# Mixing attention in a vision tower: turn each image whole, split it in channel rows, and skip the masked quarter of the scores

## The chip, the cores and the metric

The kernel runs on one core of one Trainium2 chip. The metric is device microseconds of one execution. Measured before the change: 1089.76 us, the median of three runs (1089.47 to 1090.37). All arithmetic that matters here is float32, or float32r ("fp32r" in the rows). In this program a float32 product is two matmul instructions and a float32r product is one, for which values are split into a high and a low part.

## The reference

Five stages follow each other on an array of 32 images, 128 positions (L) and 192 channels (D): a depthwise convolution with a pointwise product, normalisation and ReLU; an attention of 12 heads that this document calls mixing; a feed-forward with class experts; a second attention; a second feed-forward. The change is in mixing, which the kernel computes in one phase with the convolution. For an image with normalised rows `xn`, and for each head:

```python
Q = xn[:, None, :, :] * W_qk[None, :, None, :]            # one vector of 192 weights per head
attn = einsum("bhse,bhte->bhst", Q, Q) / sqrt(192)
attn = softmax(where(causal, attn, -inf), axis=-1)
Vv = xn[:, None] - mean(wte, axis=0)
out = einsum("bhst,bhte->bhse", attn, Vv) * (1 / (position + 1))
out = out.transpose(...).reshape(b, s, 12 * 192) @ W_o.T
```

The mask is causal: query s sees keys t up to s. For the queries 0 to 63 the keys 64 to 127 are all masked, which is a quarter of the scores.

## The kernel before

Five instruction streams are written by hand for the five engines, with semaphores between them. The mixing phase walks over the images with one `step(k, ...)` per image and engine; what a stream holds is executed in that order. The value side is reordered: since all heads share `xn`, the kernel first forms `g = xn @ W_o` for all heads at once (128 x 2304, `value_products`, lines 629 to 638), and then sums `probs_t` times `g` over the heads in one PSUM bank (`attend`, line 643).

TensorE's step for image k, in order: `scores(k)` (lines 614 and 617), `transpose_probs(k-1)` (626), `pointwise(k+2)` (583, 584), `transpose_xn(k+1)` (595, 603), `value_products(k)` (637, 638), `attend(k-1)` (643).

- Scores: the channels are 128 + 64. Three banks of `s_ps` hold four heads each (128 queries x 4 heads x 128 keys). Line 614 multiplies the first 128 channels (K=128, 512 columns), line 617 the last 64, with two of the banks on different halves of the rows.
- Value products: five pieces of 512 columns (the last has 256) go through three PSUM banks `ring`, in the order of banks 1, 2, 0, 1, 2. Each piece is five float32r products with K=128: high times high, high times low and low times high, with the 64 last channels stacked. ScalarE copies each piece from PSUM to `g` (`take_g`, line 524), and that copy frees the bank.
- Turning the image: `xn` is split into high and low parts before it is transposed. ScalarE makes the high part (498, 499), VectorE the low part (`low_part`, 351, 353), TensorE turns three float32r blocks into a bank (595) and, with four products by the identity, the sum of the parts into `o_ps` (603); VectorE copies the first (`take_xs`, 359), ScalarE the second (`take_xt`, 504).

ScalarE's step for image k is the following, which the prediction uses (the rest is `exps(k, q, 2)` after the second piece, the other pieces, ReLU and the next high part):

```python
take_probs_t(k - 1)      # three copies of 512 columns, line 510
exps(k, q, 0)            # four exponentials, line 516
take_xt(k + 1, 1 - q)    # line 504
exps(k, q, 1)
take_g(k, q, 0)          # line 524
```

VectorE's step adds the finished attention to `h` (383), does three pieces of a later convolution (315, for images up to 27) between the row maxima of the three banks (371, with the mask added), copies `xs` (359), does both normalisations of image k+2 with help from GpSimd's powers (254, 258), scales `ys` (363), takes the inverse sums (377, 379) and makes the low part. GpSimd also multiplies the probabilities by the inverse sums (268), scales `ys_half` (262) and accumulates the word table by DMA (250).

Before step 0 the weights `W_o` are loaded in four transfers, split into high and low parts by ScalarE (566), VectorE (444) and GpSimd (294). After step 31 the sums of `W_o` over the heads (452) and the mean of the word table make one correction (`fix`) that VectorE and GpSimd subtract from all images (456, 300).

## Time and profile before

| what | value |
|---|---|
| median of three runs | 1089.76 us |
| profiled execution | 1092.5 us, of which the span is 1090.7 us |
| TensorE busy | 1003.3 us (92%), 7940 matmul instructions |
| VectorE busy | 847.3 us (78%) |
| ScalarE busy | 596.9 us (55%) |
| GpSimd busy | 358.8 us (33%) |
| mean granted TensorE clock | 0.972 |

The span runs from the first to the last instruction; the profiled execution's time is 1.8 us longer. Matmuls are pipelined and their ends are modelled, so that durations in the rows overlap: the cost of one in a stream is the distance between starts. "PEld" rows are weight loads. In brackets stands the idle time before an instruction and what ended it.

### The profile page before, as it was taken

How to read it: one execution, taken by the hardware profiler on the slowest of the kernel's cores; microseconds unless marked ns; L12 is line 12 of the kernel's file. 1: busy time of each engine (PE TensorE's matmuls, PEld its weight loads, DVE VectorE, ACT ScalarE, POOL GpSimd, SP SyncE). 2: the span in 40 equal slices, each digit the busy share in tenths (PEclk: the TensorE clock that was granted, in tenths of full speed). 3: DMA queues.
4: the chain of work that ended last, by engine and by line, in shares of the span. 5: the costliest groups of instructions: out<-in, count | busy, mean ns of one | idle time of the engine just before them, and what ended most of it. 6: DMA issues, size and time to landing. Idle time of an engine off the chain costs nothing. (4 is left out here: it accounts for less than half of the span.)

```text
span 1090.7 us, 21455 instructions
## 1 busy us (share of the span) xinstructions
PE 1003.3 (92%) x7940; PEld 844.7 (77%) x7940; DVE 847.3 (78%) x2313; ACT 596.9 (55%) x1794; POOL 358.8 (33%) x280
## 2 busy tenths in 40 slices
PE   1499999999999999999995899997899999879998
PEld 1368778777777777787774789997788888779998
DVE  7688888888888888887788876683677777478884
ACT  1456556556556466465452556553555666455654
POOL 2364464565555554444324212211111111011110
PEclk9699999999999999999997899998899999989999
DMA  7965546446446454000001800000100000000000
GB/s 174 221 121 113 97 78 117 90 85 116 83 92 116 74 101 87 1 1 1 1 1 10 239 2 1 2 5 18 52 2 3 2 3 2 2 8 23 29 31 29
DMA packets 25298, 60.92 MB, mean 56 GB/s; under 512 B 3446, under 2 KB 16363, under 8 KB 24812
## 3 DMA queue, kind: packets, MB, share of 16 engines
q0 software_dynamic: 7056, 38.54, 18.5%
q1 hardware_dynamic: 18140, 21.02, 7.9%
q8 instruction: 64, 1.05, 0.4%
q14 instruction: 38, 0.31, 0.1%
HBM read 56.11 MB, written 3.15 MB: 54 GB/s over the span
## 5 line engine op out<-in xcount | busy, mean ns | idle before, releaser
L637 PE MATMUL ring<-w,xs 128*128 128x512 f32 (+1 forms) x640 | 165.9, 381 | 1.0 <-DVE xs L359 0.6
L516 ACT ACTIVATE probs<-s_ps,nmax 128x128 f32<-128x128 f32 x384 | 140.9, 430 | 7.9 <-DVE nmax L371 7.9
L637 PEld LDWEIGHTS ring<-w,xs 128*128 128x128 f32 x640 | 113.0, 191 | 29.2 <-DVE xs L359 7.2
L643 PE MATMUL o_ps<-g,probs_t 128*128 128x192 f32 x768 | 132.8, 330 | 0.9 <-ACT probs_t L510 0.9
L510 ACT ACTIVATE probs_t<-ring 128x512 f32<-128x512 f32 x96 | 50.6, 598 | 147.2 <-PE ring L626 147.2
L643 PEld LDWEIGHTS o_ps<-g,probs_t 128*128 128x128 f32 x768 | 126.8, 193 | 1.3 <-issue 1.3
L1193 PE MATMUL hid_ps_f<-xs_f,w 128*128 128x256 f32 x768 | 121.5, 290 | 6.2 <-DVE xs_f L948 6.2
L1112 ACT ACTIVATE gf_f<-hid_ps_f,b 128x256 f32<-128x256 f32 x192 | 79.7, 466 | 82.3 <-PE hid_ps_f L1195 81.9
L1193 PEld LDWEIGHTS hid_ps_f<-xs_f,w 128*128 128x128 f32 x768 | 108.0, 195 | 6.8 <-issue 3.8
L254 POOL TENSOR_TENSOR rstd<-mv,nhalf 128x1 f32<-128x1 f32 x32 | 55.4, 1732 | 172.6 <-DVE mv L324 172.6
L268 POOL TENSOR_TENSOR probs<-probs,rinv 128x1536 f32<-128x1536 f32 x32 | 88.1, 2753 | 52.2 <-DVE rinv L379 52.2
L516 ACT ACTIVATION_READ_ACCUMULATOR probs<-s_ps,nmax 128x1 f32 x384 | 103.7, 270 | 0.0
L371 DVE CUSTOM_DVE_ANT_0 s_ps<-s_ps,mask 128x128 f32<-128x128 f32 x384 | 98.6, 316 | 5.4 <-PE s_ps L617 5.4
L888 POOL TENSOR_TENSOR rstd_f<-mv_f,nhalf 128x2 f32<-128x2 f32 x32 | 29.3, 915 | 221.1 <-DVE mv_f L931 221.1
L954 DVE TENSOR_TENSOR gl_f<-gf_f,gh_f 128x512 fp32r<-128x512 f32 x96 | 70.6, 746 | 33.6 <-ACT gh_f L1117 31.6
L614 PE MATMUL s_ps<-ys,xt 128*128 128x512 f32 x192 | 89.6, 604 | 3.6 <-POOL ys_half L262 2.7
L1504 ACT ACTIVATE probs_t_a<-bank_a 128x384 f32<-128x384 f32 x128 | 55.6, 489 | 62.5 <-PE bank_a L1565 62.4
L351 DVE SCALAR_TENSOR_TENSOR xn<-hc,rstd,xn 128x192 fp32r<-128x192 f32 x32 | 79.9, 2497 | 12.3 <-ACT xn L499 12.3
L524 ACT ACTIVATE g<-ring 128x512 f32<-128x512 f32 (+1 forms) x160 | 87.9, 617 | 0.5 <-PE ring L638 0.5
L1430 DVE TENSOR_REDUCE nmax_a<-bank_a 128x3 f32<-128x384 f32 x128 | 62.4, 551 | 20.5 <-PE bank_a L1550 20.5
L315 DVE SCALAR_TENSOR_TENSOR conv<-x_pad,taps,conv 96x512 f32<-96x512 f32 (+1 forms) x108 | 73.6, 698 | 4.7 <-ACT conv L531 4.7
L1207 PE MATMUL out_ps_f<-w,gh_f 128*128 128x384 f32 x384 | 72.8, 337 | 3.0 <-DVE h L963 3.0
(190 smaller groups left out, 2156.2 us busy)
## 6 DMA issues: line engine op xcount, KB each, us to landing
wte_acc<-in_wte POOLq DMA_DIRECT2D x49, 768.0 KB, 9.7
cls_a<-in_a SPq DMA_DIRECT2D x10, 576.0 KB, 10.1
out<-h SPq DMA_DIRECT2D x16, 192.0 KB, 2.0
x_pad<-in_x SPq DMA_DIRECT2D x2, 1152.0 KB, 31.1
raw<-in_ffn_w SPq DMA_DIRECT2D x4, 384.0 KB, 7.3
g<-in_w_o SPq DMA_DIRECT2D x1, 1152.0 KB, 9.9
g<-in_w_o SPq DMA_DIRECT2D x2, 576.0 KB, 14.4
probs<-in_w_o SPq DMA_DIRECT2D x1, 1152.0 KB, 21.7
```

The source lines that it names most:

```text
L268: nc.gpsimd.tensor_tensor(probs[:, q], probs[:, q], rinv[:, q, :, None].to_broadcast([L, H, L]), ALU.mult).then_inc(probs_ready, 1)
L315: nc.vector.scalar_tensor_tensor(dst, x_pad[:, c, first:last, t:t + L], taps[:, c, t:t + 1], dst, ALU.mult, ALU.add).then_inc(conv_step, 1)
L351: nc.vector.scalar_tensor_tensor(xn[q][:, D:2 * D], hc[:, q], rstd2[:, q:q + 1], f32(xn[q][:, 0:D]), ALU.mult, ALU.subtract).then_inc(xn_l ...
L371: ins = nc.vector.tensor_tensor_reduce(head, head, mask[:], 1.0, 3e38, ALU.add, ALU.min, nmax[:, q, HG * j + i:HG * j + i + 1])
L516: ins = nc.scalar.activation(probs[:, q, i, :], s_ps[:, j, L * (i % HG):L * (i % HG) + L], ACT.Exp, bias=nmax[:, q, i:i + 1], scale=-1.0, ...
L524: nc.scalar.activation(g[q][:, lo:hi], ring[G_BANK[j]][:, 0:hi - lo], ACT.Copy).then_inc(bank_free[G_BANK[j]], 1)
L614: nc.tensor.matmul(s_ps[:, j, :], xt[q][:, 0, :], ys[:, HG * j:HG * j + HG, :].rearrange("p h l -> p (h l)"), start=True, stop=False)
L637: nc.tensor.matmul(ring[b][:, 0:hi - lo], stack[i], w5[:, i, lo:hi], start=(i == 0), stop=False)
L643: ins = nc.tensor.matmul(o_ps[:, 0:D], probs_t[:, j, :], g[q][:, D * j:D * j + D], start=(j == 0), stop=(j == H - 1))
L1112: ins = nc.scalar.activation(gf[:, c, :], hid_ps[i][:, T2 * (c % 2):T2 * (c % 2) + T2], ACT.Gelu, bias=b1[:, c:c + 1])
L1193: nc.tensor.matmul(bank[:, at:at + T2], w1[:, s, cols], xs[q][:, s % 3, :], start=(s == 0), stop=False)
L1207: nc.tensor.matmul(out_ps[:, i, 0:2 * D], gh[q][:, c, t], w2[:, c].rearrange("f s d -> f (s d)"), start=(c == 0), stop=False, skip_group_c ...
```

## The change

The parts that the diff shows:

- `xn` stays float32 and is turned whole by two float32 transposes into `o_ps` (`transpose_xn`), the last 64 channels twice, so that the second block has them in both halves of the rows. ScalarE copies `o_ps` twice, as float32 (`xt`) and as float32r (`xs_hi`); VectorE subtracts the second from `o_ps` (`low_part`, now `xs_lo`). `take_xs` and the old `low_part` go.
- `W_o` needs three blocks of rows rather than five: high, low, and "ends", which holds the last 64 channels high in one half of the rows and low in the other; which half is which changes with the piece. Three loads replace four, and GpSimd's subtraction goes to VectorE.
- Value products of a piece: one with K=64 (`open_bank`, low part of the last channels) and four with K=128 (`fill_bank`), in the order open 0, open 1, fill 0, fill 1, open 2, open 3, fill 2, fill 3, open 4, fill 4. The pieces of odd number use the other half of the rows, and other columns, than before.
- Scores: products with 64 queries each. Queries 64 to 127 get all keys, queries 0 to 63 only keys 0 to 63; for half of the heads (the last two of each bank) the queries' halves are swapped in PSUM. For K=128 and for K=64 a bank has four products (256, 256, 128 and 128 columns). `s_ps` is cleared once so that the part that is left out is finite for the mask.
- `attend`: the heads that are not swapped first, as before; each swapped head in two products of 64 queries.
- Mask and the factors 1/(position+1) have a swapped version.
- The sum over the heads is made of three blocks of `W_o`, not four.

```diff
-        w5 = sb("w5", [L, 5, GW], F32R)
+        w3 = sb("w3", [L, 3, GW], F32R)
...
-        xn = [sb(f"xn{q}", [L, 2 * D + 2 * L], F32R) for q in range(2)]
-        xs = [sb(f"xs{q}", [L, 3, L], F32R) for q in range(2)]
+        xn = [sb(f"xn{q}", [L, 2 * L]) for q in range(2)]
+        xs_hi = [sb(f"xs_hi{q}", [L, 2, L], F32R) for q in range(2)]
+        xs_lo = [sb(f"xs_lo{q}", [L, 2, L], F32R) for q in range(2)]
...
-        WO_ROWS = ([(0, 128, 0)], [(128, 192, 0), (0, 64, 64)], [(64, 192, 0)])
-        raw = [g[0][:, :], g[1][:, :], probs[:].rearrange("p a h l -> p (a h l)")[:, 0:GW]]
+        WO_ROWS = ([(0, 128, 0)], [(128, 192, 0), (128, 192, 64)])
+        WO_LOADS = 3
+        raw = [g[0][:, :], g[1][:, :]]
...
-        G_COLS = [(j * BANK, min((j + 1) * BANK, GW)) for j in range(5)]
+        ODD = 2 * BANK + 256
+        G_COLS = ((0, BANK), (ODD, ODD + BANK), (BANK, 2 * BANK), (ODD + BANK, GW), (2 * BANK, ODD))
+        HI, LO, ENDS = 0, 1, 2
...
-            pool.wait_ge(w_hi, 2)
-            nc.gpsimd.tensor_tensor(w5[0:64, 4, :], raw[1][0:64], f32(w5[0:64, 1, :]), ALU.subtract).then_inc(w_lo, 1)
...
             def low_part(k, q):
-                dve.wait_ge(xn_hi, 2 * k + 2)
-                nc.vector.scalar_tensor_tensor(xn[q][:, D:2 * D], hc[:, q], rstd2[:, q:q + 1], f32(xn[q][:, 0:D]),
-                                               ALU.mult, ALU.subtract).then_inc(xn_lo, 1)
-                nc.vector.scalar_tensor_tensor(twice(xn[q], 1), hc[:, q, None, L:D].to_broadcast([L, 2, 64]),
-                                               rstd2[:, q:q + 1], f32(twice(xn[q], 0)), ALU.mult,
-                                               ALU.subtract).then_inc(xn_lo, 1)
-
-            def take_xs(k, q):
-                dve.wait_ge(xs_in_bank, k + 1)
-                nc.vector.tensor_copy(xs[q][:].rearrange("p a b -> p (a b)"), ring[0][:, 0:3 * L]).then_inc(bank_free[0], 1)
+                dve.wait_ge(xs_hi_ready, k + 1)
+                nc.vector.tensor_tensor(xs_lo[q][:].rearrange("p c l -> p (c l)"), o_ps[:, 0:2 * L],
+                                        f32(xs_hi[q][:]).rearrange("p c l -> p (c l)"), ALU.subtract).then_inc(xs_lo_ready, 1)
...
                     head = s_ps[:, j, L * i:L * i + L]
-                    ins = nc.vector.tensor_tensor_reduce(head, head, mask[:], 1.0, 3e38, ALU.add, ALU.min,
+                    ins = nc.vector.tensor_tensor_reduce(head, head, mask[:, i // 2, :], 1.0, 3e38, ALU.add, ALU.min,
...
-                if k == 0:
-                    low_part(1, 1)
...
-                    take_xs(k + 1, 1 - q)
+                    low_part(k + 1, 1 - q)
...
+            nc.vector.memset(s_ps[:], 0.0).then_inc(s_cleared, 1)
...
-            nc.vector.tensor_tensor(w5[:, 3, :], raw[0], f32(w5[:, 0, :]), ALU.subtract).then_inc(w_lo, 1)
+            nc.vector.tensor_tensor(w3[:, LO, :], raw[0], f32(w3[:, HI, :]), ALU.subtract).then_inc(w_lo, 1)
+            dve.wait_ge(w_hi, 2)
+            for rows, cols in ((slice(64, 128), slice(0, ODD)), (slice(0, 64), slice(ODD, GW))):
+                nc.vector.tensor_tensor(w3[rows, ENDS, cols], raw[1][rows, cols], f32(w3[rows, ENDS, cols]),
+                                        ALU.subtract).then_inc(w_lo, 1)
...
-                nc.scalar.activation(xn[q][:, 0:D], hc[:, q], ACT.Identity, scale=rstd2[:, q:q + 1]).then_inc(xn_hi, 1)
-                nc.scalar.activation(twice(xn[q], 0), hc[:, q, None, L:D].to_broadcast([L, 2, 64]), ACT.Identity,
-                                     scale=rstd2[:, q:q + 1]).then_inc(xn_hi, 1)
+                nc.scalar.activation(xn[q][:, 0:D], hc[:, q], ACT.Identity, scale=rstd2[:, q:q + 1]).then_inc(xn_ready, 1)
+                nc.scalar.activation(xn[q][:, D:2 * L], hc[:, q, L:D], ACT.Identity,
+                                     scale=rstd2[:, q:q + 1]).then_inc(xn_ready, 1)
...
+                nc.scalar.activation(xs_hi[q][:].rearrange("p c l -> p (c l)"), o_ps[:, 0:2 * L],
+                                     ACT.Copy).then_inc(xs_hi_ready, 1)
...
-            def transpose_xn(k, q, used, back2):
-                pe.wait_ge(xn_lo, 2 * k + 2)
-                wait_bank(0, used)
-                for i in range(3):
-                    ins = nc.tensor.transpose(ring[0][:, L * i:L * i + L].bitcast(F32R), xn[q][:, L * i:L * i + L],
-                                              identr[:])
-                ins.then_inc(xs_in_bank, 1)
+            def transpose_xn(k, q, back2):
+                pe.wait_ge(xn_ready, 2 * k + 2)
                 if back2:
                     pe.wait_ge(h_added, k - 2)
                 for c in range(2):
-                    for part in range(2):
-                        at = (D, L)[c] * part + (0, 2 * D)[c]
-                        ins = nc.tensor.matmul(o_ps[:, L * c:L * c + L], xn[q][:, at:at + L], identr[:],
-                                               start=(c == 0 and part == 0), stop=(c == 1 and part == 1),
-                                               skip_group_check=True)
+                    ins = nc.tensor.transpose(o_ps[:, L * c:L * c + L], xn[q][:, L * c:L * c + L], ident[:])
                 ins.then_inc(xt_in_bank, 1)
 
+            HALF = ((0, 0), (64, 0), (0, HG))
+            LATE, EARLY = slice(64, 128), slice(0, 64)
+
+            def score_block(j, part, x, y, start):
+
+                rows, queries, lo, keys = ((EARLY, LATE, 2, L), (LATE, LATE, 0, L), (EARLY, EARLY, 0, 64),
+                                           (LATE, EARLY, 2, 64))[part]
+                dst = s_ps[rows, j, :].rearrange("p (h l) -> p h l", h=HG)
+                return nc.tensor.matmul(dst[:, lo:lo + 2, 0:keys], x[:, queries], y[:, lo:lo + 2, 0:keys], start=start,
+                                        stop=not start, skip_group_check=True)
+
             def scores(k, q):
+                if k == 0:
+                    pe.wait_ge(s_cleared, 1)
                 pe.wait_ge(ys0_ready, k + 1)
                 pe.wait_ge(ys1_ready, k + 1)
                 for j in range(3):
                     if k > 0:
                         pe.wait_ge(exp_ready, 3 * k - 2 + j)
-                    nc.tensor.matmul(s_ps[:, j, :], xt[q][:, 0, :],
-                                     ys[:, HG * j:HG * j + HG, :].rearrange("p h l -> p (h l)"), start=True, stop=False)
-                for j, (at, lo) in enumerate(((0, 0), (64, 0), (0, HG))):
-                    nc.tensor.matmul(s_ps[:, j, :], xt[q][at:at + 64, 1, :],
-                                     ys_half[at:at + 64, lo:lo + HG, :].rearrange("p h l -> p (h l)"), start=False,
-                                     stop=True).then_inc(s_ready, 1)
+                    for part in range(4):
+                        score_block(j, part, xt[q][:, 0, :], ys[:, HG * j:HG * j + HG, :], True)
+                for banks in ((0, 1), (2,)):
+                    for part in range(4):
+                        for j in banks:
+                            at, lo = HALF[j]
+                            ins = score_block(j, part, xt[q][at:at + 64, 1, :], ys_half[at:at + 64, lo:lo + HG, :], False)
+                            if part == 3:
+                                ins.then_inc(s_ready, 1)
 
             def transpose_probs(k, q, used):
                 pe.wait_ge(probs_ready, k + 1)
@@ -626,45 +618,60 @@
                         ins = nc.tensor.transpose(ring[j][:, L * i:L * i + L], probs[:, q, HG * j + i, :], ident[:])
                     ins.then_inc(pt_in_bank, 1)
 
-            def value_products(k, q, used, start):
-                pe.wait_ge(bank_free[0], start)
-                stack = [xs[q][:, i, :] for i in (0, 1, 2, 0)]
-                for j in range(5):
-                    lo, hi = G_COLS[j]
-                    b = G_BANK[j]
-                    wait_bank(b, used[b] + (1 if j >= 3 else 0))
-                    for i in range(4):
-                        nc.tensor.matmul(ring[b][:, 0:hi - lo], stack[i], w5[:, i, lo:hi], start=(i == 0), stop=False)
-                    nc.tensor.matmul(ring[b][:, 0:hi - lo], xs[q][:, 1, :], w5[:, 4, lo:hi], start=False,
-                                     stop=True).then_inc(g_in_bank, 1)
+            def open_bank(q, j, used):
+                lo, hi = G_COLS[j]
+                at = 64 * (j % 2)
+                wait_bank(G_BANK[j], used)
+                nc.tensor.matmul(ring[G_BANK[j]][:, 0:hi - lo], xs_lo[q][at:at + 64, 1, :], w3[at:at + 64, ENDS, lo:hi],
+                                 start=True, stop=False)
+
+            def fill_bank(q, j):
+                lo, hi = G_COLS[j]
+                dst = ring[G_BANK[j]][:, 0:hi - lo]
+                nc.tensor.matmul(dst, xs_hi[q][:, 0, :], w3[:, HI, lo:hi], start=False, stop=False)
+                nc.tensor.matmul(dst, xs_hi[q][:, 0, :], w3[:, LO, lo:hi], start=False, stop=False)
+                nc.tensor.matmul(dst, xs_lo[q][:, 0, :], w3[:, HI, lo:hi], start=False, stop=False)
+                nc.tensor.matmul(dst, xs_hi[q][:, 1, :], w3[:, ENDS, lo:hi], start=False, stop=True).then_inc(g_in_bank, 1)
+
+            def value_products(k, q, used):
+                pe.wait_ge(xs_lo_ready, k + 1)
+                open_bank(q, 0, used[1])
+                open_bank(q, 1, used[2])
+                fill_bank(q, 0)
+                fill_bank(q, 1)
+                open_bank(q, 2, used[0])
+                open_bank(q, 3, used[1] + 1)
+                fill_bank(q, 2)
+                fill_bank(q, 3)
+                open_bank(q, 4, used[2] + 1)
+                fill_bank(q, 4)
 
             def attend(k, q):
-                for j in range(H):
-                    ins = nc.tensor.matmul(o_ps[:, 0:D], probs_t[:, j, :], g[q][:, D * j:D * j + D], start=(j == 0),
-                                           stop=(j == H - 1))
+                for j in (0, 1, 4, 5, 8, 9):
+                    nc.tensor.matmul(o_ps[:, 0:D], probs_t[:, j, :], g[q][:, D * j:D * j + D], start=(j == 0),
+                                     stop=False, skip_group_check=True)
+                for j in (2, 3, 6, 7, 10, 11):
+                    for rows, queries in ((EARLY, LATE), (LATE, EARLY)):
+                        ins = nc.tensor.matmul(o_ps[rows, 0:D], probs_t[:, j, queries], g[q][:, D * j:D * j + D],
+                                               start=False, stop=(j == H - 1), skip_group_check=True)
                 ins.then_inc(pv_ready, 1)
...
-                        pe.wait_ge(xt_ready, k + 2)
+                        pe.wait_ge(xs_lo_ready, k + 2)
...
+        "mask": np.stack([mask, np.roll(mask, 64, axis=0)], axis=1),
+        "nreg": np.stack([np.roll(count, 64) if i % HG >= 2 else count for i in range(H)], axis=1),
```

## Rows read from the trace of the kernel before

**Rows 1.** Busy time by stretch: us busy (instructions) per engine, then granted clock.
```profile
250.00:300.00 50.00, 50.00 (x256) 37.90 (x255) 43.17 (x135) 29.74 (x114) 26.65 (x18) 1.00 0.51 97
```

**Rows 2.** Waits from 60 to 550 us: total, times, longest.
```profile
PEld ring L637 <- DVE xs L359: 7.0, 25, 1.0
...
DVE s_ps L371 <- PE s_ps L617: 5.4, 4, 1.4
```

**Rows 3.** Timeline of TensorE over one image: start, duration, line, tiles, count.
```profile
254.23 4.07 PE L643 MATMUL o_ps<-g,probs_t 128*128 128x192 f32 x24
...
258.13 2.74 PE L614 MATMUL s_ps<-ys,xt 128*128 128x512 f32 x6
...
260.80 1.98 PE L617 MATMUL s_ps<-ys_half,xt 64*128 64x512 f32 x6
...
262.71 1.53 PE L626 MATMUL ring<-ident,probs 128*128 128x128 f32 x12
...
264.60 0.51 PE L595 MATMUL ring<-identr,xn 128*128 128x128 f32 x3
...
265.41 0.45 PE L637 MATMUL ring<-w,xs 128*128 128x512 f32 x1
```

**Rows 4.** Timeline of TensorE where the shape of the tile changes.
```profile
260.28 0.59 PE L614 MATMUL s_ps<-ys,xt 128*128 128x512 f32 x1
...
262.19 0.59 PE L617 MATMUL s_ps<-ys_half,xt 64*128 64x512 f32 x1
...
805.44 0.86 PE L1576 MATMUL bank_a<-probs_t_a,xp_a 128*32 128x128 f32 x24
```

**Rows 5.** Timeline of ScalarE over the same image.
```profile
263.41 1.57 ACT L510 ACTIVATE probs_t<-ring 128x512 f32<-128x512 f32 x3 [4.23 <-PE ring L626]
...
266.23 0.42 ACT L504 ACTIVATE xt<-o_ps 128x256 f32<-128x256 f32 x1
...
266.49 0.42 ACT L516 ACTIVATE probs<-s_ps,nmax 128x128 f32<-128x128 f32 x1
...
267.86 0.68 ACT L524 ACTIVATE g<-ring 128x512 f32<-128x512 f32 x1
```

**Rows 6.** Timeline near image 30's fourth value bank: ScalarE, weight loads, TensorE.
```profile
549.08 0.67 ACT L524 ACTIVATE g<-ring 128x512 f32<-128x512 f32 x1
...
549.80 0.19 PEld L637 LDWEIGHTS ring<-w,xs 128*128 128x128 f32 x1 [0.44 <-ACT g L524]
...
550.15 0.40 PE L637 MATMUL ring<-w,xs 128*128 128x512 f32 x1
```

**Rows 7.** Timeline of GpSimd and VectorE before the next image's scores.
```profile
258.88 2.75 POOL L268 TENSOR_TENSOR probs<-probs,rinv 128x1536 f32<-128x1536 f32 x1 [0.94 <-DVE rinv L379]
...
259.21 2.64 DVE L351 SCALAR_TENSOR_TENSOR xn<-hc,rstd,xn 128x192 fp32r<-128x192 f32 x1 [0.41 <-ACT xn L499]
```

**Rows 8.** DMA issues: tiles, count, KB each, median us to landing.
```profile
g<-in_w_o SPq DMA_DIRECT2D x2, 576.0 KB, 14.4
...
probs<-in_w_o SPq DMA_DIRECT2D x1, 1152.0 KB, 21.7
```

**Rows 9.** Timeline of the first image: ScalarE, VectorE, TensorE.
```profile
33.47 4.14 ACT L566 ACTIVATE w<-g 128x2304 fp32r<-128x2304 f32 x2 [5.27 <-DMA probs<-in_w_o]
...
35.69 2.56 DVE L444 TENSOR_TENSOR w<-g,w 128x2304 fp32r<-128x2304 f32 x1 [5.56 <-ACT w L566]
...
40.90 6.11 DVE L315 SCALAR_TENSOR_TENSOR conv<-x_pad,taps,conv 96x512 f32<-96x512 f32 x6 [2.65 <-ACT conv L531]
...
63.46 1.53 PE L626 MATMUL ring<-ident,probs 128*128 128x128 f32 x12 [1.02 <-POOL probs L268]
```

**Rows 10.** Timeline of the end of mixing.
```profile
543.93 1.53 PE L626 MATMUL ring<-ident,probs 128*128 128x128 f32 x12
...
568.94 4.09 DVE L452 TENSOR_REDUCE wo_sum<-w 128x192 f32<-128x2304 f32 x1
...
591.98 0.36 DVE L456 TENSOR_TENSOR h<-h,ytmp 128x192 f32<-128x192 f32 x1
```

More of the change, by code:

```diff
@@ L448, in sum_heads @@
             def sum_heads(i):
[L450 to L452 removed]
+                src = f32(w3[:, i, :]).rearrange("p (h d) -> p d h", h=H)
+                nc.vector.tensor_reduce(wo_sum[:, i, :], src, AX.X, ALU.add).then_inc(wo_summed, 1)
             def add_fix(images):
@@ L645, in attend, with step @@
                 ins.then_inc(pv_ready, 1)
-            def step(k, q, ahead2, ahead1, back1, b0, b1, b2, after):
+            def step(k, q, ahead2, ahead1):
+                b0, b1, b2 = (2 * k - 1, 3 * k - 1, 3 * k - 1) if k > 0 else (0, 0, 0)
+                n = 1 if k > 0 else 0
                 scores(k, q)
-                n = 0
-                if back1:
+                if k > 0:
                     transpose_probs(k - 1, 1 - q, (b0, b1, b2))
-                    n = 1
                 if ahead2:
@@ L655, in step @@
                     pointwise(k + 2, q)
-                m = 0
                 if ahead1:
-                    transpose_xn(k + 1, 1 - q, b0 + n, after)
-                    m = 1
-                if isinstance(k, int) and k == 0:
-                    pe.wait_ge(w_lo, 2)
-                    pe.wait_ge(w_pad, 1)
-                value_products(k, q, (b0 + n + m, b1 + n, b2 + n), b0)
-                if back1:
+                    transpose_xn(k + 1, 1 - q, k > 1)
+                if k == 0:
+                    pe.wait_ge(w_lo, 3)
@@ L674, in _ @@
             pe.wait_ge(identr_ready, 1)
-            transpose_xn(0, 0, 0, False)
+            transpose_xn(0, 0, False)
             pointwise(1, 1)
-            step(0, 0, True, True, False, 1, 0, 0, False)
-            step(1, 1, True, True, True, 3, 2, 2, False)
-            for k in range(2, B - 1):
-                step(k, k % 2, k + 2 < B, True, True, 3 * k, 3 * k - 1, 3 * k - 1, True)
+            for k in range(B - 1):
+                step(k, k % 2, k + 2 < B, True)
             scores(31, 1)
-            transpose_probs(30, 0, (93, 92, 92))
-            value_products(31, 1, (94, 93, 93), 93)
+            transpose_probs(30, 0, (61, 92, 92))
+            value_products(31, 1, (62, 93, 93))
             pe.wait_ge(share_set, 1)
@@ L1735 @@
     w_out[GF, 0] = get("L1_attn_b_out")
+    mask = np.triu(np.full((L, L), 1e30, np.float32), 1)
+    count = 1.0 / np.arange(1, L + 1, dtype=np.float32)
     data = {
@@ L1765 @@
         "ident": np.eye(L, dtype=np.float32),
-        "mask": np.triu(np.full((L, L), 1e30, np.float32), 1),
-        "nreg": (1.0 / np.arange(1, L + 1, dtype=np.float32))[:, None].astype(np.float32),
+        "mask": np.stack([mask, np.roll(mask, 64, axis=0)], axis=1),
+        "nreg": np.stack([np.roll(count, 64) if i % HG >= 2 else count for i in range(H)], axis=1),
     }
```

71 lines of the change are left out of this document (29 added, 42 removed).

## Prediction

> **What bounds the kernel now.** I read the page first, then the busy time by stretch, the waits, and the timeline of one image on every engine. All sums below refer to the profiled span of 1090.7 us; that execution took 1092.5, and the median of the runs is 2.7 us below it, so I apply a difference in the span to the median. In a stretch of mixing TensorE is busy all 50 of 50 us at full granted clock, VectorE 43.2 [rows 1]. That does not make TensorE the bound alone: VectorE hardly ever waits for TensorE (4 waits from 60 to 550 us), while TensorE waits a quarter of a microsecond for VectorE's copy `xs` in nearly every image [rows 2]. The two run neck and neck; VectorE is late partly because its low part takes 2.64 us, as it lies inside GpSimd's normalisation and ends with it [rows 7]. The change relieves both. From the transposes of step 1 to those of step 30 go 480.5 us [rows 9, 10], 16.57 us an image; that is the price to compare with.
>
> The reader should follow one image from the transposes of the probabilities (T0 = 262.71) [rows 3]: value products start at T0 + 2.70, heads are summed from T0 + 8.06 (one period of 16.54 after 254.23), scores from T0 + 11.96, scores with the last channels from T0 + 14.63, next transposes at T0 + 16.54.
>
> **Part by part, on TensorE.** Lines 614 and 617 start 2.67 us apart, with 6 instructions between; the last of them starts at 260.28, the next line at 260.80 [rows 3, 4]. One instruction is thus 0.43 us (512 columns), and the change from the full array to 64 rows leaves 0.09 us after the last stream. From 260.80 to the last start of line 617 at 262.19 is 1.39 where three steps of 0.43 would make 1.28: 0.11 us of weight load is exposed. From 262.19 to the transposes is 0.52: 0.09 again. A change of shape costs 0.2 us with 128 weight columns; with 64 columns I take 0.15, half the exposed load (bounds 0.09 and 0.2). The old kernel has two changes in an image, the new one nine: scores to their second half, from there to the transposes, into and out of each of three groups of `open_bank`, and into the half products of `attend`. The Trainium skill says that a change of tiling mode drains TensorE (TensorEngine Tiling (Array Packing), Tiling Modes, Key Properties); the trace agrees, with 0.09 us.
>
> Do products on different columns run side by side? For 32 columns line 1576 shows it: 24 instructions of 128 columns in 0.86 us [rows 4], where 24 times 0.107 (a quarter of 0.43) would be 2.6. For row halves line 617 shows it: six instructions in four times 0.43. I take full overlap for 64 columns, being between the two; the other end is none.
>
> - Turning: 264.60 to 265.41 is 0.81 us for seven products [rows 3]; two float32 transposes like line 626's (twelve in 1.37, 0.11 each) are 0.22. Saves 0.46 after some overlap with the line before (bounds 0.3 and 0.6).
> - Scores, 128 channels: 768 columns a bank in two column halves, 384 side by side, 3 x 0.64; 1.95 and a drain of 0.09 against 2.67. Saves 0.63.
> - Scores, 64 channels: banks 0 and 1 on four tiles at once 0.65, bank 2 on two tiles 0.65; with 0.05 and 0.09 for the changes 1.45 against 1.91. Saves 0.46. Were the four tiles to run two at a time, 2.7.
> - `attend`: 24 starts in 3.90 us (254.23 to 258.13), 0.163 each. Six heads 1.95, six swapped heads as twelve rounds of pairs 1.95, one change: costs 0.15.
> - Value products: 25 before in 5.36 us (T0 + 2.70 to T0 + 8.06), 0.2335 for 512 columns and half of that for 256. After: 16 x 0.2335 + 4 x 0.117 = 4.2 of fills, opens 0.21 + 0.21 + 0.12, six changes 1.2: 5.75. The pairs save a product each and the changes eat it: costs 0.4.
>
> By TensorE alone an image would take 16.54 - 0.46 - 0.63 - 0.46 + 0.15 + 0.4, about 15.6.
>
> **The wait that I expect instead.** `open_bank` 3 needs bank 1 again, so it waits for ScalarE's first copy of `g`, and it now stands before fill 2 on TensorE's queue: fills 2 and 3, the last piece, `attend` and the next scores are queued behind it, and the next transposes wait for all of them. ScalarE's chain from T0 is fixed by its order: transposes arrive at 263.41, three copies, four exponentials, `xt` at 266.23, four exponentials from 266.49, copy of `g` at 267.86 [rows 5], T0 + 5.15. The second copy `xs_hi` is put into this chain and costs what `xt` does, 0.26 (266.23 to 266.49; at most its duration, 0.42): T0 + 5.41. From the start of the copy of `g` to the weight load that waits for it took 0.72 in image 30, the one place where the old order met this wait [rows 6]. So open 3 starts at T0 + 6.13, where TensorE would be there at about T0 + 5.0. The old order wants that bank only at T0 + 6.3 (15 products of 0.2335 and 0.1 of waits after 2.70) and has it at T0 + 5.87: covered. After a wait the load is exposed: 549.80 to 550.15 is 0.35 rather than 0.23 [rows 6].
>
> From there: open 3 0.32; change 0.2; fills 1.87; change 0.2; open 4 0.12; change 0.2; fill 0.47; six heads 1.95; change 0.15; halves 1.95; scores 1.95; change 0.15; second half 1.30; drain 0.09. Sum 10.92, and with 6.13 a period of 17.05, 0.48 longer than 16.57. What is saved before the wait (turning, the first pairs) is swallowed by it. With the changes of shape 0.05 off either way and `xs_hi` at its bounds, 16.8 to 17.4. The Trainium skill warns that tiling speeds up TensorE but not the emptying of PSUM, whose copies may become the limit (TensorEngine Tiling (Array Packing), Performance Considerations); the trace agrees so far as image 30 had such a wait, of 0.44 us.
>
> The other engines are not next. VectorE's 43.2 of 50 are 14.3 us an image; it loses at least the low part's 2.64 and gains a subtraction of 256 columns, about 0.4 like ScalarE's copy. Its first convolution piece will now lie in GpSimd's 2.75 us [rows 7] and end with it, some 2.1 longer: 14.2 at most, in a period of 17. 29 periods: +13.9 us.
>
> **Before and after the steady stretch.** The fourth load of `W_o` had landed at 33.47, when ScalarE's copies start [rows 9], 21.7 us after its issue at about 11.7; the two half-sized loads before it took 14.4 [rows 8], so they were there at about 26. I take 27 for the last of three (bounds 21 and 33). ScalarE's two copies of 2.07 end at 31; VectorE subtracts 2.56 beside the second copy and as much again for the ends: 34.2. Then six convolution pieces of some 0.7, which no GpSimd subtraction stretches any more: 38.4, where the old ones ended at 47.0 [rows 9]; image 1's low part behind them is gone too. 9 us earlier (bounds 4 and 12). Clearing `s_ps` replaces a memset and lies before the first data: nothing.
>
> At the end, from the transposes of step 30 to 592.34 (591.98 + 0.36) go 48.4 us [rows 10]. VectorE's late sums over `W_o` are one of 4.09 rather than two, and the correction of all images stands behind them: -4.2 (bounds -3 and -6).
>
> Sum: -9 + 13.9 - 4.2 = +0.7, on the median 1090.5 us. Three terms that cancel, and the middle one repeats an estimate good to about 0.2 us 29 times.
>
> **Rivals.**
> 1. Changes of shape cost less than in the rows, because loads for the other half of the rows are fetched ahead. The five after the wait (0.9) vanish, the period is 16.2: 29 x -0.37 - 13.2 = -24, 1066 us. For it: two row halves do start together in line 617. Against: the drain stands at every change. The Trainium skill describes a reorder window that pulls weight loads ahead when the rows don't conflict (TensorE: Matmul & The Clock Gate, Part 3, The mechanism); no row here shows it across a change of shape.
> 2. Slower: tiles of 64 rows by 64 columns run two at a time, not four; no row shows a tile cut both ways. The second half of the scores takes 2.6 rather than 1.3: 29 x (0.48 + 1.3) - 13.2 = +38, 1128 us. It decides when that half passes some 1.5 us. Were column halves serial everywhere, an image would gain 5 us (1230 us), against line 1576.
> 3. No wait for `g`, the period is TensorE's 15.7: 29 x -0.87 - 13.2 = -38, 1051 us. Against: the chain is ScalarE's own throughput.
> 4. The idle 1.2 us in each image lets the granted clock fall. Against: after 1.02 us of idle time the transposes at 63.46 take 1.53 us as elsewhere [rows 9, 3]. One image in three with 7 us at half speed would be +33: 1124 us.
>
> **How the numbers follow.** The forecast's mechanism has 0.58, within 1081 to 1099 us by its bounds; rival 1 0.20; rival 2 0.14; rivals 3 and 4 0.04 each. A measurement tells 0.2% (2.2 us) from no change. The forecast, about 5 us uncertain around +0.7, splits into 0.19 faster, 0.20 same and 0.19 slower; so faster 0.19 + 0.20 + 0.04 = 0.43, same 0.20, slower 0.19 + 0.14 + 0.04 = 0.37. The range leaves out rivals 2 and 3 and little else: 1060 to 1104. The likeliest case's own is 1081 to 1099.
>
> **What will show it.** The weight load of the fourth opening product idle about 1.2 us in each image, put down to ScalarE's `g`; a period near 17.05; the first convolution piece of a step at 2.8 us; pairs of starts a few ns apart in scores and half heads; the first part of the scores near 1.95 us and the second near 1.45; transposes of step 1 near 54. The prediction is wrong if that idle time is missing, if a change of shape is far from 0.2 us, or if the second half of the scores exceeds 1.6 us.

## Result and the profile after

The changed kernel takes 1095.55 us (median of 5 runs, 1093.97 to 1096.92), the kernel before 1089.76 beside it (5 runs, 1089.30 to 1090.37): ratio 1.0052, 95% interval 1.0037 to 1.0066. It is slower by half a per cent; the forecast was 1090.5, no change. Timed again later, 9 runs against 14, the ratio was 1.0043 (1.0025 to 1.0061).

One image of the changed kernel on TensorE, from the transposes at 275.10 (T0) to the next at 292.17; start, duration, line, tiles, count, then idle time and what ended it. The last two rows are weight loads (PEld) of the same stretch.

```profile
275.10 1.53 PE L618 MATMUL ring<-ident,probs 128*128 128x128 f32 x12
...
277.43 0.50 PE L625 MATMUL ring<-w,xs_lo 64*128 64x512 f32 x2
277.86 0.50 PE L631 MATMUL ring<-w,xs_hi 128*128 128x512 f32 x1
...
279.60 0.40 PE L634 MATMUL ring<-w,xs_hi 128*128 128x512 f32 x1
279.93 0.50 PE L625 MATMUL ring<-w,xs_lo 64*128 64x512 f32 x1
281.25 0.49 PE L625 MATMUL ring<-w,xs_lo 64*128 64x512 f32 x1 [0.82 <-ACT g L510]
281.67 0.50 PE L631 MATMUL ring<-w,xs_hi 128*128 128x512 f32 x1
...
284.62 2.11 PE L651 MATMUL o_ps<-g,probs_t 128*128 128x192 f32 x12
286.66 2.17 PE L655 MATMUL o_ps<-g,probs_t 128*64 128x192 f32 x24
288.66 2.12 PE L592 MATMUL s_ps<-ys,xt 128*64 128x256 f32 x24
290.71 1.52 PE L592 MATMUL s_ps<-ys_half,xt 64*64 64x256 f32 x24
292.17 0.44 PE L618 MATMUL ring<-ident,probs 128*128 128x128 f32 x2
```

```profile
279.92 0.18 PEld L625 LDWEIGHTS ring<-w,xs_lo 64*128 64x128 f32 x1 [0.36 <-issue]
281.25 0.18 PEld L625 LDWEIGHTS ring<-w,xs_lo 64*128 64x128 f32 x1 [1.14 <-ACT g L510]
```

Against [rows 3], by the distance between starts: the two parts of the scores take 2.05 and 1.46 us, where they took 2.67 and 1.91; the sum of heads takes 4.04 instead of 3.90. But the third opening product starts at T0 + 4.83 and the fourth, its partner on the other rows, 1.32 us later. Why is on ScalarE, in the same image:

```profile
278.61 0.42 ACT L488 ACTIVATE xt<-o_ps 128x256 f32<-128x256 f32 x1
278.88 0.43 ACT L490 ACTIVATE xs_hi<-o_ps 128x256 fp32r<-128x256 f32 x1
279.14 0.43 ACT L502 ACTIVATE probs<-s_ps,nmax 128x128 f32<-128x128 f32 x1
...
280.51 1.17 ACT L510 ACTIVATE g<-ring 128x512 f32<-128x512 f32 x2
```

The copy of the first bank starts at T0 + 5.41, although the last product into that bank began at 278.67; four exponentials stand ahead of it. Waits from 60 to 550 us (total, times, longest) show it in 28 images, and that VectorE now waits for TensorE in each, where it hardly did before [rows 2]:

```profile
DVE s_ps L361 <- PE s_ps L592: 33.4, 29, 2.4
PEld ring L625 <- ACT g L510: 31.9, 28, 1.1
...
PE ring L625 <- ACT g L510: 23.0, 28, 0.8
```

The stretch of [rows 1], now: TensorE is not busy all the time any more, VectorE has lost 7 of its 43 us, the granted clock stays at 1.00.

```profile
250.00:300.00 50.00, 47.54 (x377) 36.41 (x378) 36.16 (x123) 29.37 (x113) 25.48 (x19) 1.00 0.50 95
```

The two ends of mixing, which answer to [rows 9, 10]: first copy of `W_o` on ScalarE, transposes of step 1, transposes of step 30, GpSimd's correction of 16 images, and the first instruction of the next stage.

```profile
25.11 2.12 ACT L551 ACTIVATE w<-g 128x2304 fp32r<-128x2304 f32 x1
...
53.18 1.53 PE L618 MATMUL ring<-ident,probs 128*128 128x128 f32 x12 [0.62 <-POOL probs L267]
...
548.17 1.09 PE L618 MATMUL ring<-ident,probs 128*128 128x128 f32 x8
...
581.59 8.01 POOL L297 TENSOR_TENSOR h<-h,ytmp 128x3072 f32<-128x3072 f32 x1
...
593.95 0.84 ACT L1163 ACTIVATE w<-raw 128x768 fp32r<-128x768 f32 x1 [10.00 <-PEq L62]
```

The kernel before has its last two of these at

```profile
581.01 7.99 POOL L300 TENSOR_TENSOR h<-h,ytmp 128x3072 f32<-128x3072 f32 x1
...
593.35 0.84 ACT L1159 ACTIVATE w<-raw 128x768 fp32r<-128x768 f32 x1 [8.79 <-PEq L62]
```

| part of the span (two profiled executions) | before | after | difference | forecast |
| --- | --- | --- | --- | --- |
| to the transposes of step 1 | 63.46 | 53.18 | -10.3 | -9 |
| 29 periods | 480.5 (16.57 each) | 495.0 (17.07 each) | +14.5 | +13.9 |
| step 30 to the next stage | 49.4 | 45.8 | -3.6 | -4.2 |
| from there to the end | 497.4 | 498.9 | +1.5 | 0 |
| span | 1090.7 | 1092.8 | +2.1 | +0.7 |

### The profile page after: what moved, and what is told of

It is laid out like the page before. It is cut to its first block and busy times, and to the rows that moved or that the text cites. A ratio compares the mean times of both kernels' runs of the same rounds, so it can differ in the third digit from the quotient of the medians.

```text
span 1092.8 us, 24166 instructions
## 1 busy us (share of the span) xinstructions
PE 990.0 (91%) x9314; PEld 835.9 (76%) x9314; DVE 779.2 (71%) x2249; ACT 602.8 (55%) x1825; POOL 352.5 (32%) x279
## 5 line engine op out<-in xcount | busy, mean ns | idle before, releaser
L253 POOL TENSOR_TENSOR rstd<-mv,nhalf 128x1 f32<-128x1 f32 x32 | 60.8, 1899 | 187.5 <-DVE mv L321 187.5
L502 ACT ACTIVATION_READ_ACCUMULATOR probs<-s_ps,nmax 128x1 f32 x384 | 106.2, 276 | 0.0
L312 DVE SCALAR_TENSOR_TENSOR conv<-x_pad,taps,conv 96x512 f32<-96x512 f32 (+1 forms) x108 | 92.3, 873 | 1.4 <-ACT conv L517 1.4
L625 PE MATMUL ring<-w,xs_lo 64*128 64x512 f32 (+1 forms) x160 | 61.4, 477 | 34.8 <-ACT g L510 31.6
L625 PEld LDWEIGHTS ring<-w,xs_lo 64*128 64x128 f32 x160 | 24.1, 184 | 74.7 <-ACT g L510 41.8
L592 PE MATMUL s_ps<-ys,xt 128*64 128x256 f32 (+1 forms) x768 | 69.9, 332 | 2.9 <-POOL ys_half L261 2.9
L631 PE MATMUL ring<-w,xs_hi 128*128 128x512 f32 (+1 forms) x160 | 70.1, 438 | 0.0
L655 PE MATMUL o_ps<-g,probs_t 128*64 128x192 f32 x768 | 69.5, 330 | 0.0
L651 PE MATMUL o_ps<-g,probs_t 128*128 128x192 f32 x384 | 67.7, 326 | 1.0 <-ACT probs_t L496 1.0
```

The costliest lines, as they stand in the source:

```text
L312: nc.vector.scalar_tensor_tensor(dst, x_pad[:, c, first:last, t:t + L], taps[:, c, t:t + 1], dst, ALU.mult, ALU.add).then_inc(conv_step, 1)
L502: ins = nc.scalar.activation(probs[:, q, i, :], s_ps[:, j, L * (i % HG):L * (i % HG) + L], ACT.Exp, bias=nmax[:, q, i:i + 1], scale=-1.0, ...
L592: return nc.tensor.matmul(dst[:, lo:lo + 2, 0:keys], x[:, queries], y[:, lo:lo + 2, 0:keys], start=start, stop=not start, skip_group_check ...
L625: nc.tensor.matmul(ring[G_BANK[j]][:, 0:hi - lo], xs_lo[q][at:at + 64, 1, :], w3[at:at + 64, ENDS, lo:hi], start=True, stop=False)
L631: nc.tensor.matmul(dst, xs_hi[q][:, 0, :], w3[:, HI, lo:hi], start=False, stop=False)
```

## Experiments

Theory 1: the wait for ScalarE's first copy of `g` sets the period; what TensorE saves before it is lost, what it saves behind it counts in full. Theory 2, the rival: the changes of shape fill TensorE's time and the idle mark is slack. All edits are to the changed kernel; the kernels before that ran beside them had medians of 1090.6 to 1091.6.

**Copy the first bank earlier (e1).** In ScalarE's step:

```diff
+                take_g(k, q, 0)
                 exps(k, q, 1)
                 for j in range(5):
-                    take_g(k, q, j)
+                    if j > 0:
+                        take_g(k, q, j)
```

> ScalarE copies the first bank of g before the exponentials of bank 1 instead of after them; TensorE's order stays. Theory 1 (the wait for that copy sets the period): the copy can start at T0 + 4.0 instead of T0 + 5.4, the fourth opening product then follows the third one at once instead of 1.32 us later, the idle time put down to g is gone, the period falls from 17.07 to about 15.75 and the time by 29 x 1.32 = 38 us, to about 1058 us. Theory 2 (the nine changes of shape fill TensorE's period, and the idle time at g is only slack that would move elsewhere): the same stall shows up in front of the scores or the transposes, and the time stays within 5 us of the changed kernel, 1091 to 1100. Between them: if VectorE or GpSimd's normalisation becomes the bound (it ended 1.6 us before the transposes that need it), the period stops at 15.5 to 16.2.

1057.81 us (4 runs, 1056.98 to 1060.88), ratio to the kernel before 0.9701 (0.9676 to 0.9726), period 15.76. TensorE's rows, T0 = 277.02:

```profile
281.52 0.40 PE L636 MATMUL ring<-w,xs_hi 128*128 128x512 f32 x1
281.85 0.51 PE L627 MATMUL ring<-w,xs_lo 64*128 64x512 f32 x2
282.28 0.50 PE L633 MATMUL ring<-w,xs_hi 128*128 128x512 f32 x1
282.62 0.39 PE L634 MATMUL ring<-w,xs_hi 128*128 128x512 f32 x1
```

Its busy time from 250 to 300 us, as above:

```profile
250.00:300.00 50.00, 50.00 (x393) 38.12 (x391) 42.78 (x128) 32.68 (x128) 28.39 (x19) 1.00 0.57 107
```

The third and fourth opening products are one pair now ("x2"), no wait for `g` is left, and TensorE is busy 50 of 50 us again. One line moved on another engine makes the change 3% faster than the kernel before instead of half a per cent slower. Theory 2 is out. These rows also price a change of shape: from the last fill to the pair 0.33 where products follow each other by 0.23, from the pair to the next fill 0.43, and 0.34 to the one behind it: 0.10 + 0.20 + 0.11, 0.4 for a pair of changes.

**Another order on TensorE (e2).**

```diff
                 open_bank(q, 2, used[0])
-                open_bank(q, 3, used[1] + 1)
                 fill_bank(q, 2)
+                open_bank(q, 3, used[1] + 1)
                 fill_bank(q, 3)
```

> TensorE fills bank 2 of the value products before it opens bank 3, which costs one more pair of changes of shape; ScalarE's order stays. Theory 1 (the wait): the 0.93 us of fill 2 lie in the idle time, open 3 comes at the same T0 + 6.2 to 6.3, what follows is 0.83 us earlier, the period is about 16.25, the time 24 us shorter, near 1072 us. Theory 2 (changes of shape): one more pair of changes makes each image about 0.3 us longer, 9 us in all, near 1104 us.

1074.70 us (1072.77 to 1076.81), ratio 0.9845 (0.9825 to 0.9865), period 16.37. Theory 1 again, 0.12 longer than expected. No idle time of TensorE is put down to `g` any more (from 60 to 540 us), so that the period is work alone: it is 0.61 longer than in e1, an unpaired product (0.23) and, as what is left, a pair of changes (0.38).

**The second copy doubled (e3).**

```diff
+                nc.scalar.activation(spare[q][:].rearrange("p c l -> p (c l)"), o_ps[:, 0:2 * L], ACT.Copy)
                 nc.scalar.activation(xs_hi[q][:].rearrange("p c l -> p (c l)"), o_ps[:, 0:2 * L],
...
```

> ScalarE makes the high copy of the turned image twice, once into a tile that nobody reads. Theory 1 (ScalarE's chain to the first copy of g is the critical part of each image): every image gets longer by what one such copy adds to the chain, 0.26 us, the period is 17.33 and the time 7.6 us longer, near 1103 us. Theory 2 (ScalarE is not the bound): no change, within 2 us of the changed kernel, 1093 to 1098 us.

1103.54 us (1101.82 to 1105.39), ratio 1.011 (1.009 to 1.013); from step 2 on the steps are 17.32 to 17.35 apart (the first took 18.40; e10 below shows the same and why). The copy adds 0.26 us to the chain, and the period grows by 0.26.

**The changed kernel again (e4, e10) and the kernel before again (e11).**

> The changed kernel once more, for a second profile. Both theories: steps of 17.07 us in mixing, mixing over at 591 to 593 us. If the 2 us by which the first profile is longer than that of before lie in TensorE's clock after mixing, the span after mixing differs from the first profile's 501 us by some microseconds while mixing does not; if they lie in mixing, the span after mixing repeats within 0.5 us.

> The changed kernel once more, timed beside the kernel before and with a third profile. The steps of 17.07 us and an end 45.8 us behind the transposes of step 30 should repeat. If the transposes of step 1 come at 53 to 54 as in the first two profiles, the time is 1093 to 1095; if they come near 58 as in two of the later kernels with the same first step, it is 1097 to 1099, and the first step is what scatters the changed kernel's times.

> The kernel before once more, for a second profile. Steps of 16.57 us repeat. If the scatter of the first step belongs to both kernels, the transposes of step 1 lie anywhere from 58 to 66 instead of at 63.46; if it belongs to the changed kernel alone, they lie within 1 us of 63.46.

e4: 1093.85 us, span 1092.1. e10: 1095.93 us (9 runs, 1092.35 to 1098.80), its profiled execution 1098.23. e11: 1091.86 us. Steps of 17.06 to 17.07 (from step 2 on) and 16.57, and ends 45.7 to 45.8 and 49.4 us behind step 30, repeat. From the next stage to the end: 497.0 (e4), 498.6 (e10), 497.1 (e11); the 1.5 us of the table's last row are scatter of stages that the change does not touch. Up to 640 us the granted clock there is at half (1.2 GHz) for 17 us in all in e4, for 24 in the first profile and for 10 in e11, so that this time alone does not order them. What does not repeat is the first step: transposes of step 1 at 53.18, 54.61 and 56.15 in three profiles of one kernel, but at 63.46 and 63.02 in the kernel before. GpSimd's rows, first of e4, then of e10, then of e8 below, which has the same first step:

```profile
41.44 0.91 POOL L249 DMA_DIRECT2D wte_acc<-in_wte  x1 [13.35 <-DMA wte_acc<-in_wte]
45.05 0.88 POOL L249 DMA_DIRECT2D wte_acc<-in_wte  x1 [2.71 <-DMA wte_acc<-in_wte]
...
54.61 1.53 PE L618 MATMUL ring<-ident,probs 128*128 128x128 f32 x12 [1.52 <-POOL probs L267]
```

```profile
46.60 0.88 POOL L249 DMA_DIRECT2D wte_acc<-in_wte  x1 [3.38 <-DMA wte_acc<-in_wte]
...
56.15 2.82 PE L618 MATMUL ring<-ident,probs 128*128 128x128 f32 x12 [2.50 <-POOL probs L267]
```

```profile
48.51 0.88 POOL L249 DMA_DIRECT2D wte_acc<-in_wte  x1 [2.59 <-DMA wte_acc<-in_wte]
...
58.07 1.53 PE L618 MATMUL ring<-ident,probs 128*128 128x128 f32 x12 [2.51 <-POOL probs L267]
```

GpSimd's queue holds two loads of the vocabulary sum, each waiting for a load before it (14.3 to 19.1 us for both in the first profile and these three), ahead of the reciprocal root that image 2 needs. That root also needs VectorE's `mv`, which starts 17.7 us behind the first copy of `W_o` in each of these profiles (the copy starts at 25.11 in the first, at 26.51 in e4, 26.22 in e10, 26.94 in e8). Which of the two comes last differs. VectorE's `mv` and GpSimd's next work, `ys_half`, in the first profile and then in e10:

```profile
42.84 0.15 DVE L321 TENSOR_SCALAR mv<-mv 128x1 f32<-128x1 f32 x1
...
45.06 1.89 POOL L261 TENSOR_TENSOR ys_half<-xt,wqk 128x1024 f32<-128x1024 f32 x1
```

```profile
43.95 0.15 DVE L321 TENSOR_SCALAR mv<-mv 128x1 f32<-128x1 f32 x1
...
47.72 2.21 POOL L261 TENSOR_TENSOR ys_half<-xt,wqk 128x1024 f32<-128x1024 f32 x1
```

In the first profile and in e4 `mv` comes last: `ys_half` starts 2.2 us behind it, as in both profiles of the kernel before and in e12 below, where no load stands ahead. In e10 and e8 the loads come last: `ys_half` starts 3.77 and 4.98 us behind `mv`, 1.6 and 2.8 us late. So the first step scatters with the landing of `W_o` and, in part of the executions, with these loads.

The row of e10 shows one thing more: its transposes take 2.82 us instead of 1.53, as the granted clock is at half (0.50) from 56 to 58 us, behind 2.50 us in which TensorE waited for GpSimd:

```profile
56.00:58.00 2.00, 1.85 (x9) 1.85 (x10) 2.00 (x10) 0.60 (x1) 1.51 (x3) 0.50 0.54 68
```

Step 2 follows after 18.25 us instead of 17.07. The same shows in e7 below (18.24), but not in e8 (17.07), which had been idle for 2.51 us.

**Fewer changes of shape (e5).** ScalarE copies banks 0 and 1 ahead of both groups of exponentials, and TensorE opens 0, 1, 2, fills 0, 1, 2, opens 3, 4, fills 3, 4:

```diff
-                fill_bank(q, 0)
-                fill_bank(q, 1)
                 open_bank(q, 2, used[0])
-                open_bank(q, 3, used[1] + 1)
+                fill_bank(q, 0)
+                fill_bank(q, 1)
                 fill_bank(q, 2)
-                fill_bank(q, 3)
+                open_bank(q, 3, used[1] + 1)
                 open_bank(q, 4, used[2] + 1)
+                fill_bank(q, 3)
                 fill_bank(q, 4)
...
```

> Two edits: ScalarE copies g's first two banks before the exponentials of banks 1 and 2, and TensorE takes the opening products in two groups (0, 1, 2 and then 3, 4) instead of three, which removes one pair of changes of shape and lets product 4 run beside 3 while product 2 loses its partner. If a change costs 0.19 us as the first experiments give it (the period of the kernel with fill 2 first is 0.61 longer for one unpaired product of 0.23 and one pair of changes, 0.38), an image takes 15.76 - 0.38 + 0.12 = 15.50 us and the time is 45 us below the changed kernel, near 1050. If the wait for g comes back at the fourth or fifth opening product, the period stays at 15.8 or above, 1058 or more. If GpSimd's normalisation, which in the first experiment ended 0.4 us ahead of the transposes, becomes the bound, the period is 15.5 to 15.7, 1050 to 1056.

1054.00 us (1051.30 to 1055.48), ratio 0.9659 (0.9631 to 0.9688), period 15.498. The price of a change holds. The time is 4 us above the expectation; its transposes of step 1 start at 57.60. The next bound shows itself in the waits of weight loads from 60 to 500 us; TensorE itself is idle for it in one image alone, 0.3 us:

```profile
PEld ring L619 <- POOL probs L267: 3.6, 18, 0.5
```

**Scores as before (e6).** `scores` and `attend` as in the kernel before, mask and factors not swapped:

```diff
-                    for part in range(4):
-                        score_block(j, part, xt[q][:, 0, :], ys[:, HG * j:HG * j + HG, :], True)
+                    nc.tensor.matmul(s_ps[:, j, :], xt[q][:, 0, :],
+                                     ys[:, HG * j:HG * j + HG, :].rearrange("p h l -> p (h l)"), start=True, stop=False)
...
```

> The changed kernel with the scores as before: 128 queries a product, masked quarter computed, no swapped heads, twelve whole products a head sum; turning and value products stay changed. Theory 1 (all this lies behind the wait for g and counts in full): scores take 4.58 us instead of 3.50, the head sums 3.90 instead of 4.05, the period is 17.07 + 0.93 = 18.0, the time 27 us longer than the changed kernel, near 1122 us. Theory 2 (the shorter scores only lengthen a wait elsewhere, so that the change bought nothing with them): 1094 to 1100 us.

1122.47 us (1121.12 to 1127.28), ratio 1.0304 (1.027 to 1.0337), period 18.01. The shorter scores are worth all of 0.94 us an image: they lie behind the wait.

**The end of mixing (e7) and the clock behind it (e8).** e7 sets `POOL_IMAGES = 4` for 16; e8 adds after the last `attend`

```diff
+            for _ in range(15):
+                nc.tensor.matmul(ring[0][:, 0:D], ident[:], g[0][:, 0:D], start=True, stop=True)
```

> GpSimd corrects 4 of the 32 images at the end of mixing instead of 16, VectorE the other 28. If GpSimd's correction, whose drain ends 12.1 us after the correction's start in both kernels, is what holds the end of mixing, the next stage starts 2 to 3 us earlier after the transposes of step 30 (45.8 us from there to the first conversion of the next stage's weights in the changed kernel, here 43 to 44). If VectorE's last addition holds it, that distance stays at 45.8 or grows by VectorE's added work.

> The changed kernel with fifteen further products without use on TensorE behind the last sum of heads, some 5 us of work in its idle time before the next stage. If that idle time is what brings the granted clock down at 591.7 us, the fall comes some 5 us later, near 597, or not at all, and the stages after mixing take another time than 492 to 494 us; if the clock does not depend on it, the fall stays near 592.

e7: 1096.33 us, but with step 1 at 57.90 and step 30 at 553.82. The next stage starts 41.5 us after that, 4.3 earlier than in the changed kernel:

```profile
587.21 3.12 POOL L297 TENSOR_TENSOR h<-h,ytmp 128x768 f32<-128x768 f32 x1
...
588.97 5.38 DVE L442 TENSOR_TENSOR h<-h,ytmp 128x3840 f32<-128x3840 f32 x1
...
594.65 0.36 DVE L442 TENSOR_TENSOR h<-h,ytmp 128x192 f32<-128x192 f32 x1
...
595.31 0.84 ACT L1163 ACTIVATE w<-raw 128x768 fp32r<-128x768 f32 x1 [5.74 <-PEq L62]
```

So GpSimd's correction holds the end in the changed kernel and in the one before: 12.36 and 12.34 us from its start to the next stage, though VectorE's last addition ends 2.1 us ahead of that stage in the one and 1.0 in the other. In e7 it no longer does: VectorE's last addition ends 0.3 us ahead of the next stage.

e8: 1100.43 us, with step 1 at 58.07 and step 30 at 553.02, 4.9 us later than in the first profile, so that its single time tells nothing. The granted clock falls to half at 602.7 us, in TensorE's idle time behind the added products, where it fell at 591.7 in the first profile. Against step 30 that is 49.7 us, where it is 43.1 to 45.0 in the three profiles of the changed kernel: later by about the 5.1 us that the added products take. From the next stage to the end e8 takes 499.9 us, no less than the 497.0 to 499.2 of the first profile, e4, e7 and e10. Work without use at this place moves the fall and shows no gain.

**Together (e9, e12).** e9 has the edits of e5 and e7. e12 moves, besides, GpSimd's two loads in each step behind the normalisation:

```diff
-                for n in pieces:
-                    wte_piece(n)
                 if ahead2:
                     rstd_1(k + 2, q)
...
                 normalise(k, q)
+                for n in pieces:
+                    wte_piece(n)
```

> The two earlier copies of g, the two groups of opening products, and 4 images for GpSimd's correction, together. If the edits add up, the period is 15.50 us, the distance from the transposes of step 30 to the next stage 3 to 4 us shorter than with 16 images (47.3), so 43 to 44, and the time 3 to 4 us below the 1054 us of the two orders alone, near 1050.5. If VectorE's 28 images hold the end of mixing instead, the time stays at 1053 to 1055.

> The kernel of both orders with 4 images for GpSimd, and in each step GpSimd issues its two loads of the vocabulary sum behind the normalisation instead of ahead of the first reciprocal root. In step 0 that queue waited 12 to 16 us for the two loads before it. If this wait holds the first step and scatters it, the transposes of step 1 come at 52 to 53 us instead of 57.25, with steps of 15.50 us unchanged, and the time is 4 to 5 us below 1050.8, near 1046.5. If VectorE's or TensorE's own work in the first step holds it, they stay at 56 to 58 and the time at 1049 to 1052.

e9: 1050.83 us (5 runs, 1047.87 to 1052.24), ratio 0.9631 (0.9610 to 0.9652); 43.0 us from step 30 to the next stage. The edits add up. e12: 1049.37 us (1047.13 to 1050.23), ratio 0.9617 (0.9595 to 0.9638); the two ratios' intervals overlap, so that the move is worth nothing that these runs can tell. The wait is gone:

```profile
44.58 2.00 POOL L253 TENSOR_TENSOR rstd<-mv,nhalf 128x1 f32<-128x1 f32 x1 [16.38 <-DVE mv L321]
```

but GpSimd now waits for VectorE's `mv` until 44.58, and step 1 comes at 54.66 (57.25 in e9) rather than 52 to 53. Of these 2.6 us, 1.25 are not the move's: the first copy of `W_o` starts at 26.61 here and at 27.86 in e9. Step 2 follows after 16.84 (15.49 in e9), and from step 30 to the next stage go 44.6 us rather than 43.0, so that 1.4 and 1.6 us are given back. Both lie in products that run at a lower granted clock. The sum of heads near the end, and the stretch from 530 to 540 us, first in e9, then in e12:

```profile
533.87 3.52 PE L652 MATMUL o_ps<-g,probs_t 128*128 128x192 f32 x12
530.00:540.00 10.00, 7.41 (x49) 6.35 (x50) 7.40 (x7) 1.57 (x5) 2.42 (x1) 0.83 0.01 2
```

```profile
54.66 2.82 PE L619 MATMUL ring<-ident,probs 128*128 128x128 f32 x12 [2.49 <-POOL probs L267]
...
533.14 4.21 PE L652 MATMUL o_ps<-g,probs_t 128*128 128x192 f32 x12
530.00:540.00 10.00, 8.63 (x48) 7.54 (x48) 6.15 (x7) 0.33 (x2) 2.75 (x1) 0.66 0.01 2
```

In e12 the transposes of step 1 take 2.82 us, at a granted clock of 0.52 from 54 to 56 us; in e9 they take 1.53. Near the end, from the first product behind TensorE's idle time to the last transposes, go 9.79 us in e12 (531.37 to 541.16) and 8.23 in e9 (532.59 to 540.82), which is the whole 1.6; the mean granted clock is 0.66 and 0.83. TensorE had been idle for 2.7 us ahead of that in both. Whether the move brings the lower clock about, one profile of each cannot tell.

## Why the prediction came out as it did

The mechanism was right and is shown by e1, e2 and e3: the fourth opening product waits for ScalarE's first copy of `g`. It comes at T0 + 6.15 (forecast 6.13), the period is 17.07 (17.05), the load's idle time 1.14 us (1.2). The chain behind the wait was added up to 10.92 us, and the trace has 10.92 (281.25 to 292.17), each part within 0.02: value products 3.37 (3.38), heads 4.04 (4.05), scores 3.51 (3.49). Of the other terms, the second copy is worth 0.26 (e3), the scores and the heads together 0.94 (e6; forecast 0.63 + 0.46 - 0.15). A pair of changes of shape costs 0.38 to 0.41 us, as the 0.2 for one change says that the prediction took from [rows 4].

One of its sums is wrong: the value products' terms (fills 4.2, opening products 0.54, six changes 1.2) make 5.94 us, not 5.75, so that TensorE alone comes to 15.7 and not 15.6. e1 has 5.88 and 15.76. As the wait sets the period, the forecast does not hang on it.

By its rivals: changes of shape are not cheap (1); four tiles of 64 by 64 do run at once, 1.46 us for the second half of the scores (2); without the wait the kernel takes 1058, where rival 3 put 1051, but it needs another order; the granted clock stays at 1.00 in the steady part of mixing; it fell in the first step alone, in e10 and e7, for 1.2 us (4; its 1124 us lies outside the stated range too). The Trainium skill says that tiling does not speed up the emptying of PSUM, which may become the limit (TensorEngine Tiling (Array Packing), Performance Considerations). Here, more exactly, the place of one copy in ScalarE's order was the limit: with that copy earlier (e1) TensorE is busy all the time.

What was mis-sized is the sum's outer terms, hence no change forecast where 0.4 to 0.5% were lost:

- Start, -9: measured -10.1, -8.6 and -7.1 in three profiles of the changed kernel, against the mean of 63.46 and 63.02 in the kernel before. `W_o` was taken at 27 us and is there a little earlier (ScalarE's first copies start at 25.1 to 26.5). Where VectorE's chain comes last, as the prediction counted it, the term holds: the first two of the three. Left out were GpSimd's queue with its waits for the loads of the vocabulary sum, 1.6 us in the third and 2.8 in e8, and the half clock behind such a wait, 1.2 us in the third.
- End, -4.2, measured -3.6. It was counted on VectorE's sums and its last addition; GpSimd's correction ends it.
- Steady part, +13.9, measured +14.5: 0.02 us, 29 times.
- What is behind mixing was taken as unchanged; it scatters by 2 us.

The three profiles' spans lie 2.4, 1.7 and 6.0 us above the mean of the two of before (1090.4), the medians 5.8 and 5.2 above theirs. The profiles taken together account for most of this. Five of them have the changed kernel's mixing up to step 30 (the first, e4, e7, e8, e10): in the mean their step 1 is 7.3 us earlier than before, and the 29 steps behind it, with the two slow first ones, take 14.8 us more. With -3.6 at the end that makes +3.9, and what is behind mixing takes 498.1 us in the mean of the three and 497.2 in the two of before, another 0.9. The unprofiled runs themselves are not seen.

One sign failed: the first convolution piece of a step takes 1.55 to 1.94 us, mostly 1.57, where 2.8 was forecast. It ends 0.55 us behind GpSimd's normalisation, where the prediction had it end with it, and it starts later, because VectorE waits for the end of `attend` (43.5 us in 29 images).

## What to carry to other kernels

When work is taken from the engine that is always busy, write down when each buffer that it needs comes back, on the queue of the engine that empties it: here 0.9 us an image of shorter scores were real, and a copy behind four exponentials cost more than that. The repair was to move that copy ahead of work that was not needed yet. And size the start and the end by every queue that takes part, those that only issue loads among them.

## What was not expected of the hardware

- GpSimd's correction of 16 images shows as 8.0 us, but the next stage starts 12.3 to 12.4 us after its start, in both kernels. With 4 images it shows as 3.1 and the next stage starts 8.1 us after its start, right behind VectorE's last addition (e7).
- VectorE's addition to 8 images (1536 elements a row) took 7.87 us beside that correction, ending 1.6 us behind it, and the one to 7 images (1344) just before took 1.58; in e7, with GpSimd's correction at 3.1 us, VectorE's 20 images (3840) took 5.38.
- Pairs of products on row halves start 0.004 us apart (at 277.43 us of the first profile) and four on quarters within 0.02 (at 290.71); a pair of changes of shape cost 0.38 to 0.41 us where it was read (e1, e2).
- Behind 2.5 us of idle time in the first step TensorE's granted clock was at half (1.2 GHz) in e3, e7, e10 and e12, and full in e8.
